# Rotating attention keys with tokens on partitions, in a four-layer metaformer on one core

**Profiler page.** The page is one execution under the profiler, slowest core; times in us unless marked ns, Lnnn a source line. Parts: engine busy times, 40 slices in busy tenths (PEclk is TensorE's granted clock), DMA queues, the critical chain, the costliest instruction groups (busy, mean ns, idle before and its releaser), DMA issues.

```text
span 661.9 us, 21303 instructions
## 1 busy us (share of the span) xinstructions
PE 548.6 (83%) x8936; PEld 428.4 (65%) x8936; DVE 454.6 (69%) x1334; ACT 306.6 (46%) x507; POOL 253.1 (38%) x199
## 2 busy tenths in 40 slices
PE   0979988898799887978988798899977848899991
PEld 0566666667666755775676557656854737899991
DVE  5677757969875796697767768883579665444444
ACT  1455744285376514745753285366332613333330
POOL 6403601451280041514603251273035271677742
PEclk9989989899998997999999899897597576999996
DMA  5000007600000100000001000000000013115314
GB/s 136 1 2 1 2 3 249 229 2 18 1 4 2 35 1 3 3 17 1 3 4 32 3 2 19 1 2 2 2 2 3 15 45 104 43 54 147 117 38 144
DMA packets 17425, 24.71 MB, mean 37 GB/s; under 512 B 2578, under 2 KB 12180, under 8 KB 17268
## 3 DMA queue, kind: packets, MB, share of 16 engines
q1 hardware_dynamic: 14836, 18.17, 8.8%
q0 software_dynamic: 2496, 5.18, 2.3%
HBM read 17.12 MB, written 9.33 MB: 40 GB/s over the span
## 4 chain that ended last, share of the span: by engine, by line
PE 61%; DVE 17%; ACT 9%; issue 6%; POOL 5%; DMA 2%; DVEq 0%; SPq 0%; ACTq 0%; POOLq 0%
PE turn L692 9%; PE score L806 8%; PE score L932 7%; PE small L944 6%; PE score L759 6%; PE small L843 5%; PE turn L769 4%; DVE stats L966 4%; PE turn L771 4%; PE small L738 4%; PE small L879 3%; PE turn L709 3%; POOL dispatched L555 2%; POOL rstd L508 2%; ACT xnT L654 2%
## 5 line engine op out<-in xcount | busy, mean ns | idle before, releaser
L508 POOL TENSOR_TENSOR rstd<-veps,mhalf 128x8 f32<-128x8 f32 x28 | 46.4, 1657 | 245.8 <-DVE veps L1001 245.8
L1098 DVE TENSOR_REDUCE top<-score 128x16 f32<-128x1024 f32 (+1 forms) x48 | 58.5, 1218 | 39.6 <-PE score L806 39.5
L640 ACT ACTIVATE probT<-turn 128x512 f32<-128x512 f32 x96 | 53.1, 595 | 66.4 <-PE turn L692 66.0
L806 PE MATMUL score<-kE,qT 32*32 32x64 f32 (+1 forms) x3072 | 62.1, 258 | 9.1 <-issue 8.6
L806 PEld LDWEIGHTS score<-kE,qT 32*32 32x32 f32 (+1 forms) x3072 | 50.6, 121 | 26.4 <-issue 22.6
L692 PE MATMUL turn<-ident,prob 128*128 128x128 f32 x384 | 60.1, 308 | 7.0 <-ACT prob L634 3.8
L627 ACT ACTIVATE kE<-turn,hmask 128x512 f32<-128x512 f32 x64 | 40.2, 685 | 44.9 <-PE turn L771 44.9
L1100 DVE TENSOR_TENSOR prob<-score,top 128x1024 f32<-128x1024 f32 x48 | 58.8, 1224 | 1.6
L692 PEld LDWEIGHTS turn<-ident,prob 128*128 128x128 f32 x384 | 48.5, 158 | 13.4 <-issue 7.9
L932 PE MATMUL score<-xT,w_now 128*128 128x128 f32 x368 | 50.7, 283 | 4.2 <-issue 2.9
L564 POOL DMA_INDIRECT answers<-y_sb,home x46 | 44.9, 977 | 21.0 <-DVE y_sb L1233 11.3
(11 more groups left out here) (127 smaller groups left out, 1104.0 us busy)
## 6 DMA issues: line engine op xcount, KB each, us to landing
w_all<-in_w SPq DMA_DIRECT2D x2, 2048.0 KB, 20.5
dispatched<-in_slots_init SPq DMA_DIRECT2D x2, 1518.0 KB, 9.6
slots<-dispatched SPq DMA_DIRECT2D x6, 396.0 KB, 4.6
pairs<-answers SPq DMA_DIRECT2D x8, 256.0 KB, 3.6
ws<-in_w_s SPq DMA_DIRECT2D x4, 257.0 KB, 2.7
wt<-in_w_t SPq DMA_DIRECT2D x4, 257.0 KB, 2.6
x_in<-in_x SPq DMA_DIRECT2D x2, 512.0 KB, 4.2
vec<-in_vec_in SPq DMA_DIRECT2D x4, 256.0 KB, 4.0
```

The lines of the kernel that those rows point to most:

```text
L508: nc.gpsimd.tensor_tensor(rstd[:, q.nth % 4, :], veps[:, q.nth % 4, :], mhalf[:, :], ALU.pow).then_inc(rstd_ready, 1)
L640: nc.scalar.activation(probT[:, q.nth % 2, 2 * k:2 * k + 2, 2 * h:2 * h + 2, :].rearrange("p k g n -> p k (g n)"), turn[:, u % 2, :].rearr ...
L806: last = nc.tensor.matmul(score[b * n:(b + 1) * n, g, c * 2 * n:(c + 1) * 2 * n], qT[q.half][rows, tok:tok + n], kE[q.half][rows, :, tok:t ...
L1098: nc.vector.tensor_reduce(tops, mine, AX_X, ALU.max).then_inc(top_ready, 1)
```

**Old kernel.**

| what | value |
|---|---|
| time, median of 3 runs (lowest to highest) | 673.27 us (668.66 to 673.97) |
| span of the profiled execution | 661.9 us |
| TensorE busy (matmul) | 548.6 us, 83% |
| VectorE busy | 454.6 us, 69% |
| ScalarE busy | 306.6 us, 46% |
| GpSimd busy | 253.1 us, 38% |
| chain that ended last | PE 61%, DVE 17%, ACT 9%, issue 6%, POOL 5% |
| fold in that chain | line 769 4%, line 771 4% |

**Computes.**

```python
def _rotary(x):
    n, dh = (x.shape[-2], x.shape[-1])
    inv_freq = 1.0 / 10000.0 ** (jnp.arange(0, dh, 2, dtype=jnp.float32) / dh)
    freqs = jnp.arange(n, dtype=jnp.float32)[:, None] * inv_freq[None, :]
    freqs = jnp.repeat(freqs, 2, axis=-1)
    cos, sin = (jnp.cos(freqs), jnp.sin(freqs))
    x1 = x[..., 0::2]
    x2 = x[..., 1::2]
    x_rot = jnp.stack((-x2, x1), axis=-1).reshape(x.shape)
    return x * cos + x_rot * sin

def _attention(x, w_qkv, w_out, b_out):          # x: (blocks, n, 128), 8 heads of 16
    q, k, v = jnp.split(x @ w_qkv, 3, axis=-1)
    q, k, v = (to_heads(q), to_heads(k), to_heads(v))
    q = _rotary(q)
    k = _rotary(k)
    attn = softmax(einsum('bhid,bhjd->bhij', q, k) * 16 ** -0.5)
    out = einsum('bhij,bhjd->bhid', attn, v)
    ...

for i in range(4):
    x_s = _attention(_layernorm(x), ...)         # over patches
    x_t = _attention(_layernorm(x + x_s), ...)   # over times
    x = _layernorm(x_s + x_t) + x
```

**Patch.** The key projection swaps its operands, in four products of 128 columns, so that keys come out with tokens on partitions and channels along the free axis. VectorE multiplies by tables laid out that way; the swap of neighbouring channels is done by reading each pair backwards. GpSimd adds the two parts in place, ahead of its two query operations of the same tile. The fold waits for that sum and transposes the tile in four pieces. The swap matrix goes; two small tables are loaded in its place (12 loads instead of 11).

```diff
@@ gpsimd, step project
                     for t in range(2):
                         tile = q.proj // 2 + t
                         cols = slice(t * BANK, (t + 1) * BANK)
 
+                        pool.wait_ge(rope_done, 2 * tile + 2)
+                        nc.gpsimd.tensor_tensor(rope1[:, 2 * tile % 4, :], rope1[:, 2 * tile % 4, :], rope2[:, 2 * tile % 4, :],
+                                                ALU.add).then_inc(key_sum, 1)
                         pool.wait_ge(swapped, tile + 1)
@@ tensor, step project
-                            nc.tensor.matmul(score[:, i % 4, :], w[:, off:off + P], cols, start=True,
-                                             stop=True).then_inc(proj_full, 1)
+                            if j == 0:
+                                for c in range(4):
+                                    last = nc.tensor.matmul(score[:, i % 4, c * P:(c + 1) * P], cols[:, c * P:(c + 1) * P],
+                                                            w[:, off:off + P], start=True, stop=True)
+                            else:
+                                last = nc.tensor.matmul(score[:, i % 4, :], w[:, off:off + P], cols, start=True, stop=True)
+                            last.then_inc(proj_full, 1)
@@ tensor, step fold
-                        pe.wait_ge(rope_done, 2 * tile + 1)
-                        nc.tensor.matmul(turn[:, u % 2, :], ident[:, :], rope1[:, 2 * tile % 4, :], start=True, stop=False)
-                        pe.wait_ge(rope_done, 2 * tile + 2)
-                        nc.tensor.matmul(turn[:, u % 2, :], exch[:, :], rope2[:, 2 * tile % 4, :], start=False,
-                                         stop=True).then_inc(turn_full, 1)
+                        pe.wait_ge(key_sum, tile + 1)
+                        for c in range(4):
+                            cols = slice(c * P, (c + 1) * P)
+                            last = nc.tensor.transpose(turn[:, u % 2, cols], rope1[:, 2 * tile % 4, cols], ident[:, :])
+                        last.then_inc(turn_full, 1)
@@ vector, step project
+                    def key_times(dst, i, row):
+
+                        src = score[:, i % 4, :].rearrange("p (h n k) -> p h n k", n=DH // 2, k=2)
+                        turned_table = (ks_s if q.kind == S else ks_t)[:, row, None, :].broadcast_to([P, BANK // DH, DH])
+                        return nc.vector.tensor_tensor(
+                            dst[:, i % 4, :].rearrange("p (h n k) -> p h n k", n=DH // 2, k=2), src[:, :, :, ::-1] if row else src,
+                            turned_table.rearrange("p h (n k) -> p h n k", k=2), ALU.mult)
+
...
-                        times(rope1, 2 * tile, 0).then_inc(rope_done, 1)
-                        times(rope2, 2 * tile, 1).then_inc(rope_done, 1)
+                        key_times(rope1, 2 * tile, 0).then_inc(rope_done, 1)
+                        key_times(rope2, 2 * tile, 1).then_inc(rope_done, 1)
@@ tables
+def key_table(length):
+
+    import numpy as np
+    cos_sin = rope_table(length)
+    return np.ascontiguousarray(cos_sin[0:DH, :, np.arange(P) % length].transpose(2, 1, 0))
```

More of the change, by code:

```diff
@@ L274, in metaformer @@
 def metaformer(nc, x, w_s, w_t, vec_in, rope_s, rope_t, headmask, ident_in, pairmask,
-               router, centre_in, exch_in, w1, w2, route_const, triangle, slots_init, out):
+               router, centre_in, rope_ks, rope_kt, w1, w2, route_const, triangle, slots_init, out):
     ctx = ExitStack()
@@ L293, in metaformer @@
         rope2 = at("rope2", [P, 4, BANK], 8192)
-        exch = at("exch", [P, P], 19968)
+        ks_s = at("ks_s", [P, 2, DH], 19968)
+        ks_t = at("ks_t", [P, 2, DH], 20096)
         def halves(name, slot):
@@ L389, in metaformer @@
         q_sine = sem("q_sine")
+        key_sum = sem("key_sum")
         score_full = sem("score_full")
@@ L452, in _ @@
                              (cs_t[:, :, :], rope_t), (hmask[:, :], headmask), (pmask[:, :], pairmask),
-                             (rt[:, :], router), (centre[:, :], centre_in), (exch[:, :], exch_in), (rc[:, :], route_const), (tri[:, :, :], triangle)):
+                             (rt[:, :], router), (centre[:, :], centre_in), (ks_s[:, :, :], rope_ks), (ks_t[:, :, :], rope_kt), (rc[:, :], route_const), (tri[:, :, :], triangle)):
                 sp.dma_start(dst, src).then_inc(loaded, 16)
@@ L511, in _ @@
                     table, length = (cs_s, PATCH) if q.kind == S else (cs_t, TIME)
-                    pool.wait_ge(loaded, 16 * 11)
+                    pool.wait_ge(loaded, 16 * 12)
                     for t in range(2):
@@ L569, in _ @@
         def _(act):
-            act.wait_ge(loaded, 16 * 11)
+            act.wait_ge(loaded, 16 * 12)
             act.wait_ge(rt_full, 1)
@@ L682, in _ @@
         def _(pe):
-            pe.wait_ge(loaded, 16 * 11)
+            pe.wait_ge(loaded, 16 * 12)
             nc.tensor.matmul(score[:, 0, 0:EXPERTS], centre[:, :], rt[:, :], start=True, stop=True).then_inc(rt_full, 1)
@@ L1062, in _ @@
                                                  1.0).then_inc(ready, 1)
-                        dve.wait_ge(loaded, 16 * 11)
+                        dve.wait_ge(loaded, 16 * 12)
                     table, length = (cs_s, PATCH) if q.kind == S else (cs_t, TIME)
@@ L1311 @@
         "centre": (np.eye(P) - 1.0 / P).astype(np.float32),
-        "exch": -np.eye(P, dtype=np.float32)[np.arange(P) ^ 1],
+        "rope_ks": key_table(PATCH),
+        "rope_kt": key_table(TIME),
         "w1": np.ascontiguousarray(a["L0_ffn_W1"]),
```

**Forecast.** TensorE, nearly without a gap, was taken as the chain, with GpSimd entering it. Per layer +0.3 - 1.9 + 1.3 us came to about zero; with 2 us allowed in all for slower TensorE, 675 us was predicted, range 664 to 687.

**Outcome.** New time over old: 1.0161, so slower.

The changed kernel takes 681.08 us, median of 4 runs (679.93 to 683.55), against 672.4 us for the kernel before (668.66 to 673.97, 4 runs): the estimated ratio is 1.0161, 95% interval 1.0115 to 1.0208 (the two medians divided give 1.0129). The profiled execution spans 678.1 us, where that of before spanned 661.9; its mean granted TensorE clock is 0.879, where it was 0.917.

The account below looks back on a forecast made before the run.

Parts of the forecast that it names:

- The freed work: TensorE's fold and key projection: fold 1.7 to about 0.5 us per tile, projection 0.15 us more; some 33 us less over 32 tiles.
- The sum and its place: GpSimd's key sum costs 1.28 us; behind the previous tile's query product and sum, second tile's keys come about 3.9 us after the first's.
- Temporal step, second half: Rotation ends long before the fold, so transposes do not wait; ScalarE's second key copy moves up about 1.9 us, kept.
- Spatial steps: Second half: two key sums ahead of GpSimd's last sum; the fold ends near 190.1 us, about 1.8 us later.
- The next temporal fold: Temporal fold after the second half's spatial step: shortened but paced by GpSimd, recovers about 1.5 us.
- next layer's first half: Spatial step: GpSimd's first product slips behind a key sum; fold ends near 269.6 instead of 268.35 us, 1.3 us later.
- may also slow TensorE: New pauses of up to 3 us may slow TensorE's passes, as 0.23 instead of 0.13 us behind temporal scores; 2 us allowed in all.
- The sum per layer: Spatial and temporal terms of one layer added: +0.3 - 1.9 + 1.3 us, about zero.
- The strongest way to the other side: GpSimd's sums stay hidden and half of TensorE's 33 us is kept: 657 us; faster by over 1% had chance 0.22.

**Why the prediction was right.**

The forecast was 675 us, in a range of 664 to 687, with no change of over 1% as the likeliest case and slower more likely than faster; the changed kernel took 681.1 us against 672.4 (ratio 1.0161, interval 1.0115 to 1.0208). The time lies in the range, and the mechanism, that GpSimd enters the chain and eats what TensorE saves, was the one named. The size was not: 2 us were forecast and 8.7 measured, and the range of 23 us was wide enough to hold it. Of the three outcomes, slower by over 1% came, which was the second in order with a chance of 0.35.

**Main cause.** The change frees TensorE of work and puts a sum on GpSimd between the rotation of the keys and their transposes, and TensorE waits for that sum. In the trace these waits are 31.0 us. With the sums alone taken out (the keys then lack their sine part) the kernel took 649.0 us, 0.977 of the kernel before (interval 0.969 to 0.985), which took 665.2 us beside it. So the new layout without the sums is worth some 16 us, and the sums, which turn 0.977 into 1.016, cost some 26 us.

**The freed work.** Taken for a loss of 33 us on TensorE: 1.7 us of fold per tile becoming 0.5, against 0.15 us more for the key projection. The transposes took 0.6 us per tile at the full clock, as forecast. That little of it would reach the end was right, and without the sums only about half of it does: waits for VectorE (9.2 us), ScalarE's key copies and others come in its place.

**The sum and its place.** Forecast: 1.28 us each, and 3.9 us from the first tile's keys to the second's. Measured: 1.27 us and 3.80 us. With the second sum moved ahead of one query operation the distance was 2.45 us, TensorE's waits fell from 31.0 to 21.7 us and the two middle layers of the trace from 125.0 and 122.0 to 119.7 and 119.4 us; with no sums those layers took 117.5 and 116.8 us. GpSimd's order is therefore part of the cost. The times of that run, 662.2 to 681.8 us, lie too far apart to say how large a part.

**Temporal step, second half.** Forecast: no wait for the sum, and 1.9 us gained. Measured in the first middle layer: no wait, and the scores start 2.9 us earlier, counted from the step's statistics on GpSimd (20.0 instead of 22.9 us).

**Spatial steps.** Forecast for the second half: the fold ends 1.8 us later. Measured from the start of the last statistics ahead of it: 10.5 us (191.68 to 202.18) instead of 8.2 us (180.09 to 188.30), so 2.3 us. The next temporal fold was to recover 1.5 us, paced by GpSimd; it did not wait for its sum and recovered 0.6 and 1.1 us in the two middle layers. In the next layer's first half the fold was to end 1.3 us later; counted from the temporal scores it ended as late as before (18.4 us behind them), and the loss came behind it, in the clock. The term that was mis-sized is the next one: the new pauses "may also slow TensorE", for which the forecast allowed 2 us over the whole kernel. The value products right behind the wait ran at a granted clock of 0.50 instead of 1.00 and took 3.57 us instead of about 2.2, and those behind the next layer's spatial fold 3.61 instead of 2.02 us. That is 1.4 and 1.6 us in one layer; in the next it was 1.4 and 1.1 us. The mean granted clock of the execution fell from 0.917 to 0.879.

**The sum per layer.** Forecast: +0.3 - 1.9 + 1.3 us, about zero. The two middle layers measured +0.1 and -1.1 us, so the balance held there. That is luck in part, since its terms were larger on both sides.

**What the forecast left out.** It carried that balance over all four layers, and in the two traces the loss lies in the outer two. In the last layer GpSimd has two bias operations right behind the query sums, and the next statistics behind those; from its first operation of the temporal step to these statistics it worked for 12.4 us instead of 10.0, and they came 22.0 us behind the step's own statistics instead of 20.3 (20.2 without the sums). In the changed kernel the chain that ended last runs through these operations. The stage ahead of this one took 56.0 us at a mean granted clock of 0.75; two traces of the kernel before took 53.6 us at 0.78 and 46.2 us at 1.00 for it, so how much of that the change causes stays open.

In the first layer TensorE's instruction stream paused for 3.89 us under the weight loads and then ran at the lower clock for 20.5 us; the stretch behind the pause took 44.1 us, where it took 34.6 and 38.2 us in two traces of the kernel before. The same pause, 3.89 us long, stands in all four traces of the new layout with the loads at that place, with the sums on GpSimd, reordered, on VectorE or left out, and in neither of the two of the kernel before. It is not the main cause: with the loads moved it went, that stretch fell to 35.1 us, and the changed kernel still took 679.9 us, against 671.9 us for the kernel before with its loads moved too. In the traces of these two kernels the changed one is 1.0 us ahead at the end of the first layer, loses 3.0 us in the two middle layers and 5.2 us in the last layer and the experts. Moving the loads has a cost of its own (671.9 against 665.2 us in the kernel before), so what share of the 8.7 us the pause has stays open. What TensorE waited for in it is not shown.

**The strongest way to the other side.** It was 657 us, some 16 us below the kernel before, if the sums stayed hidden. The run without sums, also some 16 us below the kernel before (649.0 against 665.2), shows that this side was priced about right; the sums were not hidden.

**Not the engine alone.** The same sum on VectorE, shorter by itself at 0.69 us, made the kernel slower still: 688.4 us, 1.0396 of before (1.0248 to 1.0544). The second sum of each step took 1.5 us there, while GpSimd was in a query sum, TensorE still waited 27.8 us for the sums, and its waits for VectorE's residual sums ahead of the value products rose from 0.9 to 5.1 us. On either engine an operation between rotation and transposes lay on the path.

**What to carry to other kernels.**

Work taken from the busiest engine is worth only what the new chain leaves of it: here 33 us of TensorE work, by the forecast's estimate, bought 16 us, and a 1.27 us sum per tile on an engine that is busy for 38% of the time cost some 26. Before moving an operation to an engine that is idle on average, read when its input is ready, when its result is wanted, and what its fixed order puts in between. A wait on a busy TensorE also has to be priced with the work behind it at the lower clock, which in the middle layers added 1.1 to 1.6 us to some 2 us of products behind each 3.2 us wait.

**What the runs showed of the hardware.**

VectorE's addition of two SBUF operands was held up by GpSimd's operations: with the key sums on VectorE, a sum of 128x512 float32 took 0.69 us alone and 1.49 to 1.54 us when a GpSimd operation of 1.27 us was under way. The Trainium skill says so on the page "SBUF — State Buffer", section "SBUF: two separate sides": the two engines share a port pair under an exclusive lock, and a VectorE operation with two SBUF inputs waits for a GpSimd one that reads SBUF. The trace agrees. VectorE's products that read PSUM kept their 0.68 us beside the same GpSimd operations.

The same sum took 1.27 us on GpSimd and 0.69 us on VectorE, 1.8 times. The Trainium skill, page "GPSIMD Engine Reference", section "4.1 Engine selection", puts elementwise work with two inputs at about twice as slow on GpSimd; these runs come near it.

TensorE's clock moves a kernel by nearly as much as this change does. In two traces of the unchanged kernel the same stretch of the last layer, with the same instructions, took 53.6 us at a mean granted clock of 0.78 and 46.2 us at 1.00: 7.4 us, against 8.7 us for the change.
